# Self-attention on one core: VectorE serves pieces one step later, constant products before the piece, tables prepared in five parts

### What does this kernel compute?

```python
x = x + _L0_attn_ref(_layernorm(x), L0_attn_W_qkv, L0_attn_W_o)      # stage A, the part changed
x = x + _L0_xattn_ref(_layernorm(x), ctx, ctx, mask, ...)            # stage B
x = x + _L0_ffn_ref(_layernorm(x), ...)                              # stage C
x = x + _L1_attn_ref(_layernorm(x), ...)                             # stage D
x = x + _L1_xattn_ref(ctx, ctx, _layernorm(x), ...)                  # stage E
x = x + _L1_ffn_ref(_layernorm(x), ...)                              # stage F

def _L0_attn_ref(x, W_qkv, W_o):
    qkv = jnp.einsum('bsm,qhdm->qbhsd', x, W_qkv)
    Q, K, V = (qkv[0], qkv[1], qkv[2])
    scores = jnp.einsum('bhqd,bhkd->bhqk', Q, K)
    scores = jnp.where(causal_mask, NEG_INF, scores) * scale
    attn = jax.nn.softmax(scores, axis=-1)
    ctx = jnp.einsum('bhqk,bhkd->bhqd', attn, V)
    ...
```

### Which lines change?

VectorE handles the pieces of step i in step i + 1, behind that step's maxima. TensorE issues the constant products of step 8 and later ahead of the step's piece. The tables (`prepare_small`) are made in parts at steps 7, 9, 14, 16 and 17 instead of all at step 7; `cst` moves from step 8 to step 12. GpSimd normalises the two contexts at its steps 9 and 17 instead of ahead of the loop.

```diff
+PREPARE_AT = (7, 9, 14, 16, 17)
-_place("A", 8, "F", 0, "cst")
+_place("A", 12, "F", 0, "cst")
...
-STEPS = {"A": 4 * SLOTS * PAIRS + 19, ...
+STEPS = {"A": 4 * SLOTS * PAIRS + 20, ...
...
                         if name == "cst":
-                            pe.wait_ge(prep_dve, 4 + rnd)
+                            pe.wait_ge(prep_dve, 5 if rnd else 2)
...
-                        pieces("A", i)
                         if i < FILL_FROM:
+                            pieces("A", i)
                             keep_warm(FILL, 4)
                         if FILL_FROM <= i < 4 * SLOTS * PAIRS + 13 and i % 8 not in (5, 6):
...
                             for _ in range(FILL):
                                 mm(bank[6][:], ident_b, causal_b, start=True, stop=True)
+                        if i >= FILL_FROM:
+                            pieces("A", i)
...
-                    def prepare_small():
+                    def prepare_small(part):
+                        if part == 0:
+                            if rnd == 0:
+                                dve.wait_ge(ld_small, 2 * 16)
+                                dve.wait_ge(prep_pool, 1)
+                                chain(v.tensor_scalar(padbias[0:S2, :], mask_w[:].bitcast(U8), NEG, None, ALU.mult))
+                            v.tensor_copy(padbias_r[:], padbias[:, rnd * SLOTS:rnd * SLOTS + SLOTS]) \
+                                .then_inc(rs["pad_ready"], 1)
+                        if part == 1:
+                            chain(v.memset(ones, 1.0))
+                            v.tensor_tensor(keysq, keysF[:], keysF[:], ALU.mult).then_inc(prep_dve, 1)
+                        if rnd == 0 and part == 2:
                             v.scalar_tensor_tensor(wFgate[:], keysF[:], 2.0, rwF[:], ALU.mult, ALU.add)
                             v.tensor_scalar(bqE[:], ones, bE[:, 1:2], None, ALU.mult)
+                        if rnd == 0 and part == 3:
                             v.tensor_scalar(wD8[:], wDraw[:], GRID, None, ALU.mult).then_inc(prep_dve, 1)
+                        if rnd == 0 and part == 4:
+                            dve.wait_ge(prep_dve, 3)
                             v.tensor_copy(wD[:], wD8[:]).then_inc(prep_dve, 1)
...
-                        if i == 7:
-                            prepare_small()
...
-                        pieces("A", i)
+                        if i in PREPARE_AT:
+                            prepare_small(PREPARE_AT.index(i))
+                        if i:
+                            pieces("A", i - 1)
...
-                    norm_ctx(0)
-                    norm_ctx(1)
                     for i in range(STEPS["A"]):
...
+                        if i in (9, 17):
+                            norm_ctx(i // 17)
```

More of the change, by code:

```diff
@@ L163 @@
 SPLIT_AT = {i: [(w, k) for w in SPLITS for k in range(2) if SPLITS[w][k] == i] for i in range(8 * E1)}
-STEPS = {"A": 4 * SLOTS * PAIRS + 19, "B": SLOTS * PAIRS + 6, "C": SLOTS * MT0 + 6, "D": 2 * UNITS + 14,
+STEPS = {"A": 4 * SLOTS * PAIRS + 20, "B": SLOTS * PAIRS + 6, "C": SLOTS * MT0 + 6, "D": 2 * UNITS + 14,
          "E": 0, "F": SLOTS * E1 * FT1 + 9}
@@ L1206, in stats @@
                             last.then_inc(rs["stats_ready"], 1)
-                    def prepare_small():
[L1210 to L1217, removed]
+                    def prepare_small(part):
[10 more added lines that the diff above has]
+                        if rnd == 0 and part == 2:
                             v.scalar_tensor_tensor(wFgate[:], keysF[:], 2.0, rwF[:], ALU.mult, ALU.add)
                             v.tensor_scalar(bqE[:], ones, bE[:, 1:2], None, ALU.mult)
+                        if rnd == 0 and part == 3:
                             v.tensor_scalar(wD8[:], wDraw[:], GRID, None, ALU.mult).then_inc(prep_dve, 1)
-                            dve.wait_ge(prep_dve, 2)
+                        if rnd == 0 and part == 4:
+                            dve.wait_ge(prep_dve, 3)
                             v.tensor_copy(wD[:], wD8[:]).then_inc(prep_dve, 1)
-                        v.tensor_tensor(keysq, keysF[:], keysF[:], ALU.mult).then_inc(prep_dve, 1)
                     def piece(stage, s, name, rs=rs):
```

### What does the profiler show before the change?

How to read it: one execution, slowest core, us unless ns; L and a number is a source line. 1 busy time by engine, 2 the same in 40 slices (tenths; PEclk the granted TensorE clock), 3 DMA queues, 4 the chain that set the end, 5 groups by cost and what they waited for, 6 DMA issues and landing times.

```text
span 1436.3 us, 22195 instructions
## 1 busy us (share of the span) xinstructions
PE 1250.1 (87%) x6737; PEld 766.7 (53%) x6827; DVE 984.5 (69%) x2559; ACT 790.2 (55%) x1565; POOL 619.7 (43%) x1007
## 2 busy tenths in 40 slices
PE   8999999997776687999888989999977676889997
PEld 3344566543444365777633445665434343657775
DVE  6666544466886668888766765435568866688887
ACT  1555344335986655666525643444268776556664
POOL 4224201104887544555622232011158875445553
PEclk9899999999999899999989999999999987999999
DMA  7000000000000021111100000000000000111111
GB/s 263 1 1 1 1 1 1 1 0 1 2 2 2 16 59 44 45 45 45 47 30 1 2 1 1 1 1 1 0 1 1 2 1 23 52 44 45 45 51 38
DMA packets 18152, 32.93 MB, mean 23 GB/s; under 512 B 1726, under 2 KB 6386, under 8 KB 17906
## 3 DMA queue, kind: packets, MB, share of 16 engines
q1 hardware_dynamic: 18034, 31.51, 7.1%
HBM read 30.45 MB, written 1.05 MB: 22 GB/s over the span
## 4 chain that ended last, share of the span: by engine, by line
PE 60%; POOL 12%; DVE 12%; issue 10%; ACT 4%; DMA 0%; POOLq 0%; DVEq 0%; SPq 0%; ACTq 0%
POOL shared_acf L1654 7%; PE low_banks L809 4%; PE low_banks L936 3%; PE low_banks L938 3%; PE low_banks L937 3%; PE bank L783 3%; PE low_banks L860 2%; PE bank L869 2%; PE low_banks L924 2%; PE bank L770 2%; PE low_banks L856 2%; PE low_banks L926 2%; PE low_banks L925 2%; PE bank L629 2%; PE low_banks L796 2%
## 5 line engine op out<-in xcount | busy, mean ns | idle before, releaser
L1654 POOL TENSOR_SCALAR shared_acf<-shared_acf,drin 128x512 bf16<-128x512 f32 x256 | 184.3, 720 | 55.9 <-DVE drin L1501 35.2
L1134 ACT ACTIVATE shared_acf<-shared_bd 128x512 f32<-128x512 int8 x256 | 160.0, 626 | 60.5 <-POOL shared_acf L1654 56.5
L892 PE MATMUL low_banks<-cb,shared_acf 128*128 128x128 bf16 x1024 | 108.0, 234 | 78.7 <-POOL shared_acf L1654 43.0
L1688 POOL TENSOR_SCALAR hidden_r<-hid_extra 128x512 fp32r<-128x512 f32 x128 | 112.2, 876 | 98.5 <-ACT hid_extra L1148 57.0
L892 PEld LDWEIGHTS low_banks<-cb,shared_acf 128*128 128x128 bf16 x1024 | 75.5, 104 | 144.1 <-POOL shared_acf L1654 83.4
L1423 DVE CUSTOM_DVE_ANT_0 low_banks<-low_banks,cb 128x128 f32<-128x128 f32 (+3 forms) x256 | 118.8, 517 | 24.4 <-PE low_banks L730 24.2
L1688 POOL TENSOR_SCALAR hidden_r<-shared_bd 128x512 fp32r<-128x512 f32 x128 | 95.0, 743 | 91.6 <-ACT shared_bd L1148 84.6
L936 PE MATMUL low_banks<-hidden_r,weights_r 128*128 128x512 f32 x256 | 104.9, 410 | 32.0 <-DVE hidden_r L1527 16.1
L1493 DVE COPY shared_bd<-low_banks 128x512 bf16<-128x512 bf16 x256 | 105.4, 414 | 29.8 <-PE low_banks L892 27.8
L1527 DVE TENSOR_TENSOR hidden_r<-hid_extra,hidden_r 128x512 fp32r<-128x512 f32 x128 | 97.4, 771 | 36.0 <-POOL hidden_r L1688 35.9
L1527 DVE TENSOR_TENSOR hidden_r<-shared_bd,hidden_r 128x512 fp32r<-128x512 f32 x128 | 89.5, 699 | 22.7 <-POOL hidden_r L1688 22.6
(11 more groups left out here) (267 smaller groups left out, 3257.4 us busy)
## 6 DMA issues: line engine op xcount, KB each, us to landing
w1F<-in_f_w SPq DMA_DIRECT2D x40, 256.0 KB, 2.7
w2F<-in_f_w SPq DMA_DIRECT2D x40, 256.0 KB, 2.7
X<-in_x SPq DMA_DIRECT2D x4, 256.0 KB, 3.5
wBk<-in_b_wk SPq DMA_DIRECT2D x1, 1024.0 KB, 9.7
out<-shared_acf SPq DMA_DIRECT2D x4, 256.0 KB, 3.4
cf<-in_const_f SPq DMA_DIRECT2D x1, 968.0 KB, 13.0
cb<-in_const_b SPq DMA_DIRECT2D x1, 864.0 KB, 14.6
small<-in_w_small SPq DMA_DIRECT2D x1, 709.0 KB
```

What stands on the lines that cost most here:

```text
L892: last = tr(bf_bank(2 + j % 2)[:, k * P:k * P + P], Pb[:, j % 4, k * P:k * P + P], ident_b)
L1134: av(Ed[:, j % 4, :], y8[:, j % 4, :], ACT.Exp, scale=1.0 / GRID, accum_out=dsum[:, j % 4:j % 4 + 1]).then_inc(rs["d_exp"], 1)
L1654: g.tensor_scalar(Pb[:, j % 4, :], Ed[:, j % 4, :], drin[:, j % 4:j % 4 + 1], 8.0, ALU.mult, ALU.add).then_inc(rs["d_p4"], 1)
L1688: g.tensor_scalar(hh[:, i % 3, :], hid1[i % 4], 1.0, 1.0, ALU.mult, ALU.mult).then_inc(rs["f_hi"], 1)
```

### How fast was the old version?

| | before |
|---|---|
| median of 3 runs | 1434.62 us (1429.91 to 1441.93) |
| the profiled execution | 1438.01 us, span 1436.3 us |
| mean granted TensorE clock | 0.959 of full speed |
| PE busy | 1250.1 us (87%) |
| DVE busy | 984.5 us (69%) |
| ACT busy | 790.2 us (55%) |
| POOL busy | 619.7 us (43%) |

### Did it help?

The kernel now needs 2.7% more time.

The changed kernel took 1479.44 us (median of 4 executions, 1472.44 to 1481.85), the kernel before 1438.28 us beside it. The ratio is 1.0274, with a 95% interval of 1.0231 to 1.0318: slower by 2.7%. The profiled execution of the changed kernel took 1472.44 us, the fastest of its four.

A forecast was written before the change was run, and what follows sets the result against it. In self-attention no engine is full; TensorE is busiest and may run only two score banks ahead of VectorE's mask-and-maximum pair. 1434.6 - 3.7 - 7 + 5 - 4 gave about 1425 us, range 1409 to 1440.

The forecast's parts named there:

- The gain from doing a maximum first: Self-attention, both rounds: VectorE does a maximum before ScalarE's half is ready; a third of 10.0 us score-matmul waits, 7 us saved.
- The late bank: Shared piece bank comes free one maximum pair later; 0.5 us more at five places a round, 5 us added.
- strongest way to the other side: Late bank service delays the next piece at nearly all of some twenty VectorE pieces per round, 1 us each: 1455 us.
- The clock: TensorE's clock in two self-attention stretches, 3.6 and 5.1 us short of full; 4 us counted back as preceding waits go.
- the order of the constant products: Constant products ahead of the piece: same work, hiding part of a wait for the piece's input; no size given.
- The waits at the heads of the rounds: Table wait of 1.61 us in round 0, GpSimd wait of 1.64 us and smaller table wait in round 1 go: 3.7 us.

### Why was the prediction wrong?

**The main cause.** The late service by VectorE makes the kernel slower. A piece is a product or a transpose that TensorE writes into the shared bank 7; its service is VectorE's reading of it, which empties the bank. A kernel whose only change is that VectorE serves each piece one step later, behind that step's row maxima, takes 1.0506 of the time before (1516.7 us); with this alone taken out of the change, the rest takes 0.9885 (1428.71 us). The maxima of step i + 1 need scores that TensorE issues only after piece i, so a piece served behind them is served late. TensorE then stands at the next piece, or at the keys-first scores (the second pass over the scores), which need the sum of the M piece, the transposed maxima. It issues the following scores later, and VectorE in turn stands idle for them. The two engines take turns where they had overlapped. VectorE's idle time ahead of its maxima rose from 24.2 to 104.3 us in the changed kernel, and TensorE's waits in stage A for a service by VectorE from 15.8 to 39.2 us. Both stages A together grew by 36.8 us: 21.6 us in which TensorE isn't busy, which is about the growth of these waits (23.4 us), and 15.2 us in which it is busy longer with the same work.

**The gain from doing a maximum first: one wait shrank, no time was gained.** The prediction took 7 us from the score matmuls' waits for VectorE, because VectorE would do a maximum where it had waited for ScalarE. In both stages A the weight loads of the scores waited 19.8 us for the maxima before and 13.4 us after, 6.4 us less. With the late service as the only change they still waited 18.5 us, so it hardly shortens this wait by itself. Nor is the wait the time that the step saves: VectorE's idle time moved from "waits for ScalarE" to "waits for TensorE". The wait for ScalarE that the prediction put down to Q pieces was for K pieces (the line that ended it writes the keys).

**The late bank: the step that failed.** The prediction gave the later emptying of the shared bank 5 us, 0.5 us at five places a round. TensorE's waits for VectorE's service grew by 23.4 us (39.2 - 15.8), nearly five times as much. 10.3 us of it are the M pieces' sums, which the prediction hadn't counted at all: keys-first scores need them two steps later, and the maxima and the sum, 0.70, 0.73 and 0.68 us one after the other, no longer fit. The timeline of the changed kernel shows it at one M piece:

```profile
50.19 1.06 PE L634 MATMUL bank<-cf,M 128*128 128x128 f32 x4
...
51.78 0.70 DVE L1428 CUSTOM_DVE_ANT_0 low_banks<-low_banks,cb 128x512 f32<-128x512 f32 x1 [1.27 <-PE low_banks L731]
...
52.40 0.73 DVE L1428 CUSTOM_DVE_ANT_0 low_banks<-low_banks,cb 128x512 f32<-128x512 f32 x1
...
53.05 0.68 DVE L1262 TENSOR_TENSOR weights_r<-weights_r,bank 128x512 fp32r<-128x512 f32 x1
...
53.78 0.50 PE L719 MATMUL bank<-weights_r 32*128 32x512 f32 x2 [1.25 <-DVE weights_r L1262]
```

From the transpose to the keys-first scores these are 3.59 us. In the kernel before they were 2.11 us, without a wait:

```profile
47.69 0.66 PE L633 MATMUL bank<-cf,M 128*128 128x128 f32 x4
...
48.73 0.68 DVE L1255 TENSOR_TENSOR weights_r<-weights_r,bank 128x512 fp32r<-128x512 f32 x1
...
49.80 0.68 PE L718 MATMUL bank<-weights_r 32*128 32x512 f32 x2
```

Of the 1.48 us between the two, 1.25 us are the wait; the transposes themselves took 1.06 us instead of 0.66 us. The rest of the 23.4 us are waits for the bank, as where a K piece (a projection to the keys) is followed by another piece in the next step: 3.66 us from one to the other instead of 2.78 us. Nor was it a matter of five places: with only the M pieces and those with a neighbour in the next step served late the kernel took 1.0369 of the time before, and with only the spaced pieces late 1.0133. In that kernel TensorE waited for a late piece two steps back as well, 4.4 us at one line and 2.9 us at another in the whole run. That each late piece also costs something whatever waits for it isn't excluded by these two times. The prediction named a strongest way to the other side, at 1455 us: the late service in front of nearly every next piece, 1 us each, which cancels the gains and adds 20 us. That was this mechanism for the bank, without the M pieces' sums, and its 20 us are near the 21.6 us that TensorE stood more. The measured 1479.44 us is beyond it, since TensorE was also busy 15.2 us longer, which neither the forecast nor this way counted.

**The clock: wrong in sign.** The prediction counted 4 us back, from a clock that falls less once the waits at the head of each round are gone. In stage A the granted clock went from 0.95 to 0.92 and 0.90, and TensorE was busy 15.2 us longer for the same work; with the late service alone it was 0.83 and 39.3 us. It has two levels, 1.2 and 2.4 GHz, so a clock of 0.83 is a third of the time at the lower one. TensorE's busy time multiplied by the clock of its stage, an estimate from these figures, is 243.6 us before, 247.1 us in the changed kernel and 245.4 us with the late service alone. So nearly all of the longer busy time goes with the lower clock. The waits themselves are short: with the late service as the only change, TensorE's longest wait for a service was 2.8 us, at `cst`. The Trainium skill, in TensorE: Matmul & The Clock Gate, section A second HAM failure mode: psum-queue depth-cycling, tells of an engine that idles briefly and often between groups of matmuls and swings between the two levels. The profiles agree as far as they go: the four kernels that serve pieces late had 26.3 to 56.6 us of these waits in stage A and a mean clock of 0.91 to 0.83 there; the four that don't had 11.7 to 15.9 us and 0.94 or more. Within the groups the order isn't strict: 26.3 us of waits came with 0.90, and the 39.2 us of the changed kernel with 0.91. That the waits bring the clock down is argued from this and not shown; no run here held the waits and kept the clock.

**Constant products and tables: small, and partly within the noise.** The prediction gave the order of the constant products (products whose result nobody reads) no time of their own; alone it gained 0.65% (0.9935, 0.9900 to 0.9969). The waits at the heads of the rounds were put at 3.7 us; the tables in parts, `cst` (a constant of the last stage) four steps later and the contexts moved came together to 0.9967 (0.9931 to 1.0003). The 1.64 us wait for GpSimd went, but `cst` now waits 0.9 us in each round for the K piece ahead of it, instead of 1.6 and 0.5 us for the tables. The constant products ahead of the piece should also shorten the delay of a late service, since with the old order they stand between the piece and the next scores: at the same M piece, the scores followed 1.90 us after its start with the late service alone (55.88 to 57.78) and 0.99 us in the changed kernel (50.19 to 51.18). This fits the change as a whole being milder (1.0274) than the product of its parts (1.0506 x 0.9885 = 1.0385), but no run isolates it.

### What carries over to other kernels?

Before a service is moved behind other work of its engine, look at what that other work waits for. If it waits for the engine that also waits for the service, the move closes a loop, and "let it do something useful first" becomes taking turns. Count every consumer of the served result, not only the next user of its buffer, and compare the new delay with the distance in steps that the placement leaves. Look for the price of added short waits in two places: here the time not busy and the longer busy time grew by 37.0 and 39.3 us with the late service alone, by 21.6 and 15.2 us with the whole change. When a change has several parts, a run with one part left out is worth as much as a run with it alone: here it showed a 1.2% gain hidden in a 2.7% loss.

### What did the runs show of the hardware that was not expected?

Single waits of at most 2.8 us for VectorE, spread over stage A and adding up to 56.6 us of its 361.0 us, came with a granted clock of 0.83 over both stages, where 15.8 us of such waits in 284.7 us came with 0.95. Which of the two brings about the other, no run here shows.
